# Eight-core fused transformer kernel: unscaled queries with the inverse length folded into the exponential, the floor on GpSimd, more PSUM banks for the last gated chunks, and a new order of work

**Profile.** The page is one execution under the profiler, slowest core; times in us unless marked ns, Lnnn a source line. Parts: engine busy times, 40 slices in busy tenths (PEclk is TensorE's granted clock), DMA queues, the critical chain, the costliest instruction groups (busy, mean ns, idle before and its releaser), DMA issues.

```text
span 487.9 us, 10177 instructions; the slowest of 8 cores (484.0 to 487.9 us)
## 1 busy us (share of the span) xinstructions
PE 390.2 (80%) x3624; PEld 264.8 (54%) x3624; DVE 342.1 (70%) x766; ACT 285.1 (58%) x601; POOL 185.3 (38%) x259
## 2 busy tenths in 40 slices
PE   4597877899867997687989789888788998887733
PEld 2233333467744674333436567767666777675522
DVE  5188898563245545678998899899898889756423
ACT  1426665774135324565777587898686878577411
POOL 2886631010011111212474756727481747312010
PEclk9999999899979998759999899999999999989965
DMA  7821130000002012720001251010101010001000
GB/s 210 199 66 43 41 88 6 3 1 1 0 1 69 0 43 53 198 61 19 3 5 24 50 138 34 2 34 2 35 1 34 2 37 1 12 15 44 1 21 12
DMA packets 26708, 19.62 MB, mean 40 GB/s; under 512 B 4225, under 2 KB 23298, under 8 KB 26658
## 3 DMA queue, kind: packets, MB, share of 16 engines
q1 hardware_dynamic: 26658, 18.97, 15.4%
HBM read 8.54 MB, written 0.52 MB: 19 GB/s over the span
## 4 chain that ended last, share of the span: by engine, by line
PE 28%; DVE 28%; ACT 7%; issue 7%; DMA 4%; POOL 3%; SPq 2%; DVEq 0%; POOLq 0%; ACTq 0%
PE psum L70 14%; DVE local_terms L1220 6%; DVE attention_row_max L573 3%; DVE local_length L1222 3%; DMA local_w_qkv<-in_local_w_qkv 2%; ACT local_prob_q L1351 2%; DVE local_minus_max L1255 2%; DVE local_qk L1235 2%; PE psum L1178 2%; PE psum L774 2%; PE psum L452 1%; PE psum L475 1%; SPq L264 1%; DVE gated_whole L1628 1%; ACT gated_gate L1580 1%
## 5 line engine op out<-in xcount | busy, mean ns | idle before, releaser
L573 DVE TENSOR_REDUCE attention_row_max<-psum 128x2 f32<-128x512 f32 x128 | 81.4, 682 | 34.2 <-PE psum L475 33.3
L604 ACT ACTIVATE attention_prob<-psum 128x512 f32<-128x512 f32 x128 | 70.1, 596 | 33.1 <-PE psum L480 32.4
L475 PE MATMUL psum<-attention_k_stack,attention_q_stack 64*128 64x256 bf16 x256 | 47.9, 304 | 22.3 <-DVE attention_row_max L573 15.4
L1406 POOL TENSOR_TENSOR local_rlength<-local_length_held,base_minus_half 128x8 f32<-128x8 f32 x32 | 55.8, 1744 | 0.0
L1399 POOL TENSOR_TENSOR local_qk<-local_terms 128x256 f32<-128x256 f32 x64 | 45.7, 735 | 22.3 <-DVE local_terms L1220 21.9
L70 PE MATMUL psum<-network_hid,network_h_parts 128*128 128x512 f32 x192 | 46.7, 397 | 0.5 <-DVE network_whole L860 0.4
L70 PE MATMUL psum<-local_w_qkv_parts,local_shifted_parts 128*128 128x512 f32 x144 | 45.1, 426 | 2.3 <-DVE local_shifted_parts L75 2.3
L475 PEld LDWEIGHTS psum<-attention_k_stack,attention_q_stack 64*128 64x128 bf16 x256 | 16.0, 99 | 56.4 <-DVE attention_row_max L573 35.1
L1351 ACT ACTIVATE local_prob_q<-psum,local_minus_max 128x128 f32<-128x128 f32 x128 | 36.6, 370 | 14.1 <-DVE local_minus_max L1255 13.7
L480 PE MATMUL psum<-attention_q_stack,attention_k_stack 64*128 64x256 bf16 x256 | 44.0, 291 | 0.8 <-ACT attention_prob L604 0.7
L1220 DVE TENSOR_TENSOR local_terms<-psum,local_rotary 128x512 f32<-128x512 f32 x64 | 40.9, 680 | 2.1 <-ACT local_squares L1306 1.9
(11 more groups left out here) (188 smaller groups left out, 942.8 us busy)
## 6 DMA issues: line engine op xcount, KB each, us to landing
attention_q_stack<-attention_qk_part SPq DMA_DIRECT2D x48, 64.0 KB, 2.0
attention_k_stack<-attention_qk_part SPq DMA_DIRECT2D x48, 64.0 KB, 2.0
local_v_middle<-local_v SPq DMA_DIRECT2D x12, 132.0 KB, 2.4
local_w_qkv<-in_local_w_qkv SPq DMA_DIRECT2D x2, 768.0 KB, 8.5
network_whole<-in_ffn_h SPq DMA_DIRECT2D x1, 1024.0 KB, 8.4
network_hid<-in_ffn_h SPq DMA_DIRECT2D x1, 1024.0 KB, 11.9
gated_w<-in_gated_w SPq DMA_DIRECT2D x2, 384.0 KB, 4.3
local_v_middle<-local_late_v SPq DMA_DIRECT2D x4, 132.0 KB, 2.3
```

What stands on the lines that cost most here:

```text
L475: return nc.tensor.matmul(self.scores_q[e][:, qt, :], q[first:first + GROUP_ROWS, u, P * qt:P * qt + P], k[first:first + GROUP_ROWS, u, :] ...
L573: nc.vector.tensor_reduce(self.row_max[(n + 1) % 2][:, :, 2 * u + e], self.scores_q[e], AX.X, ALU.max).then_inc(self.max_found, 1)
L604: nc.scalar.activation(self.prob[u % 4][:, e, :, :], self.scores_k[e], ACT.Exp, scale=float(HD) ** -0.5).then_inc(self.exp_done, 1)
L1406: nc.gpsimd.tensor_tensor(self.rlength[:, use, :], self.length2_held[:, use, :], self.consts["minus_half"][:, 0:LHEADS], ALU.pow).then_inc ...
```

**Timings so far.**

| what | value |
|---|---|
| time before, median of 3 runs | 489.31 us (489.27 to 489.69) |
| time of the profiled execution | 489.76 us |
| its span on the slowest core | 487.9 us (cores: 484.0 to 487.9) |
| TensorE matmul busy | 390.2 us, 80% of the span |
| VectorE busy | 342.1 us, 70% |
| ScalarE busy | 285.1 us, 58% |
| GpSimd busy | 185.3 us, 38% |
| chain that ended last | TensorE 28%, VectorE 28%, ScalarE 7%, issue 7% |

**Computes.**

```python
# x: (32, 256, 128); 8 heads of 64; window 64; two layers
for l in range(2):
    h = shift_token(x)
    q, k, v = split(h @ wqkv[l])                       # 3 x 512 columns
    q = l2norm(q) * q_scale;  k = l2norm(k) * k_scale  # norm over the 64 of a head
    q, k = rotary_xpos(q, k)
    x = x + local_softmax(8 * q @ k.T, mask) @ v @ wo[l]
    h = layernorm(shift_token(x)) * g + b
    a, gate = split(h @ w1[l] + b1[l])                 # 2 x 341 columns
    x = x + (a * gelu(gate)) @ w2[l] + b2[l]
out = layernorm(x_before + x)
```

**Change tried.** In the local attention only k is multiplied by its inverse length. The queries are transposed as they are; the scores are then too large by the length of each query row, and the exponential takes the inverse length as its per-row scale. The row maximum is multiplied by the same factor in a new small VectorE instruction, which gives the exponential's bias. The floor of the squared length (a maximum with a constant) goes from VectorE to GpSimd. The transposes of q wait for the rotary sum instead of the scaling. The inverse lengths are kept in a ring of three.

A PSUM bank is now an object that knows what its last user must have done before it is taken. Chunks gated0 to gated4 stay in bank 5; gated5 uses banks 6 and 7, gated6 banks 5 and 7, gated7 banks 6 and 0, with successive steps of the hidden layer in different banks. The order of the steps on each engine is written anew for the whole program.

```diff
+class Bank:
+    def __init__(self, psum, index):
+        self.index, self.all, self.left_at = index, psum[:, BANK * index:BANK * (index + 1)], None
+        self.halves = [self.all[:, 0:SEQ], self.all[:, SEQ:2 * SEQ]]
+        self.tiles = [half.rearrange("p (t d) -> p t d", d=D) for half in self.halves]
+    def take(self, pe, left_at):
+        if self.left_at:
+            pe.wait_ge(*self.left_at)
+        self.left_at = left_at
...
-            if use < 2:
-                at_least(pe, self.v_ready, 2 * m - 1 + use)
-            else:
-                pe.wait_ge(self.squared, 4 * m + use - 1)
-                pe.wait_ge(self.terms_done, 8 * m + 2 * (use - 1))
+            self.qkv_banks[use % 2].take(pe, (self.terms_done, 8 * m + 2 * use + 2) if use < 4 else (self.v_ready, 2 * m + use - 3))
...
-            pe.wait_ge(self.scaled_qk, 4 * m + 2 * which + 2)
-            self.take_misc(pe, (self.qk_taken, 4 * m + use + 1))
+            if which:
+                pe.wait_ge(self.scaled_k, 2 * m + 2)
+            else:
+                pe.wait_ge(self.added, 8 * m + 6)
+            self.misc_bank.take(pe, (self.qk_taken, 4 * m + use + 1))
...
+            at_least(dve, self.held, 4 * (m - 1) + use + 1)
             nc.vector.tensor_reduce(self.length2[:, use, :], self.squares[use % 2][:, :].rearrange("p (h d) -> p h d", d=LHD),
                                     AX.X, ALU.add).then_inc(self.length_done, 1)
-            at_least(dve, self.rlength_done, 4 * (m - 1) + use + 1)
-            dve.wait_ge(self.length_done, 4 * m + use + 1)
-            nc.vector.tensor_scalar(self.length2_held[:, use, :], self.length2[:, use, :], SQ_FLOOR, None,
-                                    ALU.max).then_inc(self.held, 1)
-
-        def to_unit(m, which):
-            dve.wait_ge(self.rlength_done, 4 * m + 3 + which)
-            for tile in range(2):
-                i = 2 * tile + which
-                x = self.qk[m % 2][:, i, :].rearrange("p (h d) -> p h d", d=LHD)
-                r = self.rlength[:, i, :].rearrange("p (h d) -> p h d", d=1).to_broadcast([P, LHEADS, LHD])
-                nc.vector.tensor_tensor(x, x, r, ALU.mult).then_inc(self.scaled_qk, 1)
+
+        def to_unit(m, tile):
+            dve.wait_ge(self.rlength_done, 4 * m + 2 * tile + 2)
+            dve.wait_ge(self.added, 8 * m + 4 * tile + 4)
+            x = self.qk[m % 2][:, 2 * tile + 1, :].rearrange("p (h d) -> p h d", d=LHD)
+            r = self.rlength[m % T_RING][:, 2 * tile + 1, :].rearrange("p (h d) -> p h d", d=1).to_broadcast([P, LHEADS, LHD])
+            nc.vector.tensor_tensor(x, x, r, ALU.mult).then_inc(self.scaled_k, 1)
...
+                dve.wait_ge(self.scored, PAIRS * m + pair + 1)
+                at_least(dve, self.bias_made, PAIRS * m + pair - 1)
+                minus_max = self.minus_max[pair % 2][:, :, :]
+                nc.vector.tensor_reduce(minus_max, self.scores.rearrange("p e (t k) -> p e t k", t=2),
+                                        AX.X, ALU.max, negate=True).then_inc(self.max_found, 1)
                 at_least(dve, self.exp_done, PAIRS * (m - 1) + pair + 1)
...
+                dve.wait_ge(self.max_found, PAIRS * m + pair + 1)
+                dve.wait_ge(self.rlength_done, 4 * m + 3)
+                nc.vector.tensor_tensor(self.bias[pair][:, :, :], minus_max, self.of_queries(m, pair), ALU.mult).then_inc(self.bias_made, 1)
...
-                                                   bias=self.minus_max[pair][:, e, tile:tile + 1])
+                                                   bias=self.bias[pair][:, e, tile:tile + 1],
+                                                   scale=self.of_queries(m, pair)[:, e, tile:tile + 1])
...
-            at_least(pool, self.scaled_qk, 4 * m)
+            at_least(pool, self.exp_done, PAIRS * (m - T_RING + 1))
+            at_least(pool, self.scaled_k, 2 * (m - T_RING + 1))
+            pool.wait_ge(self.length_done, 4 * m + use + 1)
+            at_least(pool, self.rlength_done, 4 * (m - 1) + use + 1)
+            nc.gpsimd.tensor_scalar(self.length2_held[:, use, :], self.length2[:, use, :], SQ_FLOOR, None,
+                                    ALU.max).then_inc(self.held, 1)
             pool.wait_ge(self.held, 4 * m + use + 1)
...
+# banks of a gated chunk: transpose in, normed transpose, three hidden steps, out, transpose out
+GATED_BANKS = {0: (5, 5, 5, 5, 5, 5, 5),
...
+               4: (5, 5, 5, 5, 5, 5, 5),
+               5: (7, 7, 7, 6, 7, 6, 7),
+               6: (5, 5, 5, 7, 5, 7, 5),
+               7: (6, 6, 6, 0, 6, 0, 6)}
...
-        if layer == 1 and place:
-            pe.wait_ge(self.ln_out.z_ready, self.TILES * place)
-        elif c:
-            pe.wait_ge(self.out_taken, c)
+        at_t.take(pe, (self.ln.z_ready, self.TILES * (c + 1)))
...
-            if m:
-                pe.wait_ge(self.hid_whole, GB * c + m)
-            for to, e in ((self.psg, 1), (self.psa, 0)):
+            at_up[m].take(pe, (self.hid_whole, GB * c + m + 1))
+            for to, e in ((at_up[m].halves[1], 1), (at_up[m].halves[0], 0)):
...
     "tensor": one_by_one(
...
-        "weigh1 2, gated6 1, score1 1, weigh1 1, gated6 1, weigh1 1, gated6 1, weigh1 1, gated6 1, weigh1 1, gated6 1, "
-        "weigh1 1, gated6 1, weigh1 1, gated6 3, weigh1 1, gated6 1, weigh1 1, gated6 2, gated7 11, gated4 1, "
-        "gated5 1, gated6 1, gated7 1, prep1 1, gated7 1, gated6 1, gated7 1"),
...
+        "gated5 2, weigh1 1, gated5 1, score1 1, weigh1 1, gated5 1, score1 1, weigh1 2, gated6 1, score1 1, gated6 1, "
+        "weigh1 4, gated5 1, weigh1 1, gated6 1, weigh1 1, gated5 1, weigh1 1, gated5 1, gated6 1, gated5 1, weigh1 1, "
+        "gated6 5, gated7 1, gated6 1, gated7 1, gated6 1, gated7 2, gated6 2, gated7 2, gated6 1, gated7 8, gated4 1"),
```

More of the change, by code:

```diff
@@ L917, with __init__ @@
 class LocalAttention:
-    def __init__(self, nc, sb, late, sems, psum, consts, src, x1T, weights, x_ready, region_free, late_free, turn_free,
+    def __init__(self, nc, sb, late, sems, psum, banks, consts, src, x1T, weights, x_ready, region_free, late_free, turn_free,
                  score_free, prob_free):
@@ L936, in __init__ @@
         self.mask_plain = self.terms[0][:, 0, :].rearrange("p (b n) -> p b n", b=2)
-        self.length2, self.length2_held, self.rlength = (sb(n, [P, 4, LHEADS]) for n in ("length2", "length2_held", "rlength"))
+        self.length2, self.length2_held = (sb(n, [P, 4, LHEADS]) for n in ("length2", "length2_held"))
+        self.rlength = [sb(f"rlength{i}", [P, 4, LHEADS]) for i in range(T_RING)]
         self.qk = [sb(f"qk{i}", [P, 4, INNER]) for i in range(2)]
@@ L942, in __init__ @@
         self.v_middle = [sb(f"v_middle{i}", [P, LHEADS, V_ROW]) for i in range(RING)]
-        self.minus_max = [sb(f"minus_max{i}", [P, 2, 2]) for i in range(PAIRS)]
+        self.minus_max = [sb(f"minus_max{i}", [P, 2, 2]) for i in range(2)]
+        self.bias = [sb(f"bias{i}", [P, 2, 2]) for i in range(PAIRS)]
         self.prob_q = [sb(f"prob_q{i}", [P, 2, 2, P]) for i in range(PROB_Q_RING)]
@@ L950, in __init__ @@
         bank = lambda i: psum[:, BANK * i:BANK * (i + 1)]
-        self.qkv_ps = [bank(6), bank(7)]
+        self.qkv_banks = [banks[6], banks[7]]
+        self.qkv_ps = [b.all for b in self.qkv_banks]
         self.scores = psum[:, BANK * 2:BANK * 4].rearrange("p (e n) -> p e n", e=2)[:, :, 0:SEQ]
-        self.misc = bank(0)
+        self.misc_bank = banks[0]
+        self.misc = banks[0].all
         self.prob_ps = bank(4)
         self.pv = bank(1)[:, 0:4 * V_ROW].rearrange("p (t e d) -> p t e d", t=2, e=2)
-        self.misc_left = None
         self.w_in, self.tables_in, self.ready, self.tables_made, self.rotary_made = sems(
@@ L964, in __init__ @@
             "qkv_done", "turned", "scored", "prob_turned", "pv_done", "o_turned", "out_done")
-        self.terms_done, self.length_done, self.scaled_qk, self.max_found, self.inverted, self.scaled, self.out_written = sems(
-            "terms_done", "length_done", "scaled_qk", "max_found", "inverted", "scaled", "out_written")
+        self.terms_done, self.length_done, self.scaled_k, self.max_found, self.inverted, self.scaled, self.out_written = sems(
+            "terms_done", "length_done", "scaled_k", "max_found", "inverted", "scaled", "out_written")
         self.squared, self.v_ready, self.qk_taken, self.exp_done, self.prob_taken, self.o_ready = sems(
@@ L971, in __init__ @@
         self.ones_made, self.v_middle_in = sems("ones_made"), sems(*(f"v_middle_in{i}" for i in range(RING)))
-        self.added, self.held, self.rlength_done = sems("added", "held", "rlength_done")
+        self.added, self.held, self.rlength_done, self.bias_made = sems("added", "held", "rlength_done", "bias_made")
     N_TABLE_LOADS, N_TABLES = 6, 1
@@ L995, in of, with of_queries @@
         return x[:, SEQ * (m % BATCH):SEQ * (m % BATCH + 1)]
+    def of_queries(self, m, pair):
```

(67 more changed lines are left out.)

**Estimate beforehand.** It took VectorE and TensorE together to bound the local attention, and latency the end after 450 us. 6 us from VectorE's relief and 7 us at the end made 13 us, so 476 us, range 468 to 484 us.

**Effect.** Faster: a run takes 3.5% less time than it did.

The changed kernel took 472.3 us as a median of 4 runs (471.5 to 474.5), against 489.5 us for the kernel before (4 runs): ratio 0.965, 95% interval 0.961 to 0.969. Its profiled execution took 471.7 us. Some runs are in a slower state, with a lower granted clock on one die: the medians here count them (among the four of the kernel before, 496.1 us stands apart from 489.3 to 489.7), the ratios leave them out, and without them no median moves by more than 0.3 us.

The account below looks back on a forecast made before the run.

Parts of the forecast that it names:

- What bounds the kernel: Local attention, 240 to 430 us: VectorE (36.1 of 40 us busy) and TensorE (33.3) together; after 450 us, latency.
- The relief of VectorE: Local attention: VectorE loses about 11.5 us of scaling and floors, net of new multiplications; 6 us of it becomes time.
- the sum: Whole kernel: 6 us from VectorE's relief and 7 us at the end, 13 us faster in all.
- The floor on GpSimd: Local attention: the floors moved to GpSimd cost nothing, as it is busy 19.6 of 40 us.
- The end: Last gated chunks, after 450 us: 7 us gained, 2 us from waits and 5 us from overlap.
- waits in the last chunk: Last chunk's hidden steps: with two banks, two waits for gate and product go, about 2 us.
- The overlap: End: attention's steps finish ahead of most of chunk 6, gated7 steps between gated6 steps; last chunk some 5 us earlier.
- The way to the other side: Order fits worse before 240 us, or scores' bank stalls TensorE 13 us: about 491 us; chance of slower 0.06.

**Why the prediction was right on the time and wrong on where it comes from.**

**The main cause is the new order together with two banks taken in turn by the last gated chunks.** Three steps lead from the kernel before to the changed one, each with its own run. The new order, with the engine work of before and one bank for each of chunks 5 to 7, took 483.8 us against 490.1 us: 6.3 us. The new engine work on top (less scaling, the floor on GpSimd, the bias multiplication, the longer exponential) took 482.9 us: 0.9 us, no more than the noise of the two runs, or 2.3 us by the median span of the cores. Two banks in turn on top of that gave the 472.3 us: 10.6 us. (The three come to 17.8 us and not 17.2, as the kernel before took 490.1 us beside the first run and 489.5 us beside the changed kernel.) Without the new order neither part pays so: the engine work alone took 493.9 us against 489.6 us before, 4.3 us slower, and the banks of chunks 6 and 7 brought 3.5 us back (490.4 us). The 6.3 us are not the order's by itself in the strictest sense, as that run also had the query transposes freed from the scaling and three banks for chunks 5 to 7, without which the order can't run; and chunk 5 kept its old bank in the old order, so 3.5 and 10.6 us don't compare the very same banks.

**What bounds the kernel** was read rightly in the local attention: VectorE first, at 36.1 of 40 us, with TensorE behind at 33.3, and ScalarE at 32.9, which the prediction didn't look at. After the change the three stand at 35.0, 35.5 and 35.5 us, nearly level.

**The relief of VectorE was forecast as 6 us of 11.5, with the order playing no part in it.** That step failed: it took the rows of the old order as the bound for the code by itself. In the old order the whole engine work, with the exponential kept short, gave 1.3 us (488.8 against 490.1 us), and VectorE idled more: between 320 and 360 us it was busy 34.8 us of 40, with TensorE at 33.1 us no busier than before. In the changed kernel the size looks right: with 16 multiplications added back, 12.5 us of VectorE, it took 479.6 us, 7.3 us more. But this holds with the banks taken in turn; with one bank each the engine work as a whole gave the 0.9 us named above. No run has the new order, one bank each and the short exponential, so how the relief and the banks work on each other stays open. The prediction gave the order a term only at the end, and named it otherwise as a risk.

**The cost that the sum left out is the exponential.** A per-row scale made each of 128 exponentials 0.459 us instead of 0.369 us. Taken away it gives 2.5 us back in the changed kernel (469.8 us) and 5.1 us in the old order with the engine work alone (493.9 to 488.8 us), where it turned the change into a loss. The Trainium skill ("ScalarE: Activation LUTs", section "What ACT_TABLE_LOAD costs") states about 93 ns for each such operand that an ACTIVATE reads per partition, so it could have been priced ahead of the run; the trace has 90 ns.

**The floor on GpSimd, forecast as free,** took 0.24 us there (median of 32) and its engine is busy 23.3 of 40 us. It was not run by itself, so its share stays open.

**The end was forecast as 2 us of waits in the last chunk and 5 us of overlap; the first was far too small.** Taking two banks in turn is worth 10.6 us in the new order. In the last chunk alone, from its first hidden matmul to the sum, the time fell from 10.9 us (481.55 - 470.69) to 7.1 us, and to 7.2 us with these banks in the old order. Two waits for gate and product account for 2.1 of that. The rest is TensorE's clock: with the waits between the blocks it stayed at 0.50, with 18 matmuls in one block it rose, and the nine output matmuls took 1.34 us instead of 2.31. In the new order the other two chunks pay for the waits as well, which the sum counted only for the last: with one bank each the stretch from the last attention output to the last sum took 22.5 us, with two in turn 16.5 us.

**The overlap** came as described, but smaller by itself: the last attention output starts at 443.4 us instead of 460.2 us, no longer behind chunk 6. With the new order and the engine work of before, layer 1 reached that output 6.8 us sooner than before (57.9 against 64.7 us from the end of layer 0), but what is left behind it took 3.3 us longer (23.1 against 19.8 us). So the overlap is worth some 3.5 us where 5 were forecast, and hardly any of the gain in layer 1 is VectorE's relief: the new engine work changed these two stretches to 58.7 and 22.5 us. In layer 0 the same order gave 3.0 us, for which the sum had no term.

**The way to the other side did not happen in the new order.** It had the scores' bank, held longer by the bias multiplication, stall TensorE for 0.4 us in each of 32 pairs, 13 us in all. TensorE's matmuls of the mask, the first to write that bank again, waited 3.6 us in all for the exponentials, against 3.7 us before. In the old order it did happen in part: there they waited 8.5 us, and 4.7 us once the exponential was short again. So most of it came from the longer exponential, not from the new multiplication.

**The errors offset each other.** The sum of 13 us had the banks too small, no term for the order ahead of the end and none for the exponential, and a relief that the engine work as a whole did not bring. It came within 3.7 us of the time, and that is in part luck: its items would have misled anyone who had tried the code first without the order. By the sum that was 8 us (6 of relief and 2 of waits), and it measured nothing.

**What to carry to other kernels.**

When a kernel runs from a fixed order of steps on each engine, test a change of code and a new order as a pair: the same engine work cost 4.3 us in an order laid for the old work and gave 0.9 us in one laid for the new. Test the parts of the code apart as well: here the relief of the leading engine was expected to carry the gain, and two banks taken in turn carried 10.6 of the 17.2 us. Price what the relief adds on the second and third engine as carefully as what it removes on the first; here three engines stood within 4 us of each other in 40. Where a latency chain alternates matmuls with a read of their bank, a second bank saves the waits and may bring the clock back, so look at the granted clock there before sizing it.

**What the runs showed of the hardware.**

- An exponential on 128x128 float32 from PSUM takes 0.369 us with a per-row bias, and 0.459 us with a per-row scale as well, in both orders.
- TensorE's granted clock fell in the kernel's latency-bound end, and not at the same place on every core. On the slowest core of the changed kernel it was at 0.57 from 443 to 447 us, although the engine was busy 3.58 of these 4 us, and at 1.00 from 436 to 443 us with 4.80 of 7 us busy. The 8 output matmuls took 3.64 us there, and 1.96 to 1.97 us on the other seven cores, where the clock was 1.00 in both of these windows and the engine busy 4.99 to 5.20 of the 7 us. In the slowest core of the kernel before, where the engine had been busy 5.77 of the 8 us ahead, the clock stayed at 1.00 and they took 1.74 us. The windows of the slowest core after, then before:

```profile
436.00:443.00 7.00, 4.80 (x66) 3.33 (x64) 4.02 (x15) 3.48 (x8) 0.19 (x1) 1.00 0.01 2
443.00:447.00 4.00, 3.58 (x9) 2.97 (x10) 1.06 (x3) 2.48 (x4) 0.69 (x1) 0.57 0.00 0
```

```profile
452.00:460.00 8.00, 5.77 (x63) 4.98 (x64) 3.75 (x11) 4.94 (x10) 0.00 (x0) 1.00 0.01 2
460.00:465.00 5.00, 2.11 (x12) 1.62 (x10) 2.26 (x8) 0.00 (x0) 0.90 (x2) 1.00 0.11 26
```

The Trainium skill ("TensorE: Matmul & The Clock Gate", section "What's actually happening") says that the chip sets this gate by how busy TensorE has lately been. The 7 us ahead differ too little (69% busy on the slowest core, 71% to 74% on the others) to show that; the last chunk, where the clock rose only when the waits between the blocks were gone (0.98 against 0.50), agrees with it.
